# A decoder layer on eight cores: the second batch's depthwise convolution wholly on TensorE

## The diff under test

For batch 1 all 8 blocks are convolved by TensorE: `convolve` does both blocks of a piece, the odd one into the second half of the PSUM bank, and signals once for both. The Silu of the odd blocks reads the bank and adds the bias. The GpSimd and VectorE taps of batch 1 are gone. The taps' diagonals are now made for all 8 blocks, 24 instead of 12 matrices, still by GpSimd and one in each head step of the cross attention, from one step earlier on; those of the even blocks come first, and each batch waits for its own. Batch 0 is convolved as before.

```diff
-    tap_diag = sb("tap_diag", [P, PIECES, 3, P])
+    tap_diag = sb("tap_diag", [P, NF, 3, P])
...
-            u, k = n // 3, n % 3
-            nc.gpsimd.tensor_scalar(tap_diag[:, u, k, :], ident[:, :], taps[:, k, 2 * u:2 * u + 1], 1.0,
+            f, k = (0, 2, 4, 6, 1, 3, 5, 7)[n // 3], n % 3
+            nc.gpsimd.tensor_scalar(tap_diag[:, f, k, :], ident[:, :], taps[:, k, f:f + 1], 1.0,
                                     ALU.mult, ALU.mult).then_inc(diag_done, 1)
...
-            if f % 2 == 0:
+            if b or f % 2 == 0:
                 act.wait_ge(conv_ready.sem, conv_ready.after(b, u + 1))
-                nc.scalar.activation(act_out[:, b, f, :], conv_bank[u % 2][:, 0:T], ACT.Silu,
+                nc.scalar.activation(act_out[:, b, f, :], conv_bank[u % 2][:, T * (f % 2):T * (f % 2) + T], ACT.Silu,
                                      bias=conv_bias[:, f:f + 1]).then_inc(silu_done.sem, 1)
...
             pe.wait_ge(h_done.sem, h_done.after(b, u + 1))
+            if u == 0:
+                pe.wait_ge(diag_done, 3 * PIECES * (b + 1))
             if b == 0 and u == 0:
-                pe.wait_ge(diag_done, 3 * PIECES)
...
             if u >= 2 or b:
 
-                pe.wait_ge(silu_done.sem, silu_done.after(b, 2 * u - 3))
-            for k in range(3):
-                last = mm(conv_bank[u % 2][:, 0:T], tap_diag[:, u, k, :], h[:, 2 * u, k:k + T],
-                          start=(k == 0), stop=(k == 2))
+                pe.wait_ge(silu_done.sem, silu_done.after(b, 2 * u - 2 if b else 2 * u - 3))
+            for f in (2 * u, 2 * u + 1)[:1 + b]:
+                at = slice(T * (f % 2), T * (f % 2) + T)
+                for k in range(3):
+                    last = mm(conv_bank[u % 2][:, at], tap_diag[:, f, k, :], h[:, f, k:k + T],
+                              start=(k == 0), stop=(k == 2))
             last.then_inc(conv_ready.sem, 1)
...
-                    n = 16 * b + h - 9
-                    if 0 <= n < 12:
+                    n = 16 * b + h - 8
+                    if 0 <= n < 24:
                         diagonal(n)
...
             reciprocal_deviation(1)
-            for u in range(4):
-                first_tap(1, u)
             scale_act(0)
...
             scales(0)
-            other_taps(1, 0)
             scale_h(1, 2)
-            other_taps(1, 1)
             scale_h(1, 3)
-            other_taps(1, 2)
-            other_taps(1, 3)
             largest_of_first(1)
             largest(1)
```

## The program it belongs to

```python
x = x + attn(layernorm(x), W_in, b_in, W_out, b_out)      # 16 heads of 64, rotary, causal
x = x + xattn(layernorm(x), ctx, ctx, Wq, ..., bo)        # 16 heads of 16
x = x + ffn(layernorm(x), w1, conv_w, conv_b, w2)         # x: (16, 256, 256)

def ffn(x, w1, conv_w, conv_b, w2):
    h = bit_linear(x, w1)                                  # 256 -> 1024
    h = depthwise_conv1d(h.transpose(0, 2, 1), conv_w, conv_b)   # 3 taps along the sequence, padding 1
    h = silu(h.transpose(0, 2, 1))
    return bit_linear(h, w2)                               # 1024 -> 256

def bit_linear(x, w):      # activations to 8 bits by each token's largest value, weights to -1, 0, 1
    return einsum('bsd,hd->bsh', act_quant(x), weight_quant(w))
```

## Where the time went without the edit

| | |
|---|---|
| time, median of 3 runs | 272.78 us (269.38 to 273.09) |
| the profiled execution | 269.22 us |
| its span on the slowest core | 267.1 us (the eight: 263.2 to 267.1) |
| TensorE matmul busy | 237.1 us (89%) |
| VectorE busy | 193.1 us (72%) |
| ScalarE busy | 152.6 us (57%) |
| GpSimd busy | 131.3 us (49%) |
| granted TensorE clock, mean of this core | 0.955 |

### One profiled run, no edit

How to read it: one execution, slowest core, us unless ns; L and a number is a source line. 1 busy time by engine, 2 the same in 40 slices (tenths; PEclk the granted TensorE clock), 3 DMA queues, 4 the chain that set the end, 5 groups by cost and what they waited for, 6 DMA issues and landing times. The chain is left out here.

```text
span 267.1 us, 4732 instructions; the slowest of 8 cores (263.2 to 267.1 us)
## 1 busy us (share of the span) xinstructions
PE 237.1 (89%) x1572; PEld 185.0 (69%) x1572; DVE 193.1 (72%) x390; ACT 152.6 (57%) x444; POOL 131.3 (49%) x211
## 2 busy tenths in 40 slices
PE   0977599999999999999999999999999999969273
PEld 0966477888887777667778777767766565958162
DVE  1649999547999763675664776554568787899976
ACT  3456447538876755766655586696668673644000
POOL 1047444245777542643544375465968555105321
PEclk9999977759999999999999999999999999999869
DMA  6993025898005685860000028000000000000002
GB/s 190 251 314 114 0 58 128 191 203 210 4 0 118 142 207 127 222 146 11 0 0 4 0 12 281 27 0 2 1 2 1 0 2 0 0 2 0 0 2 79
DMA packets 11495, 20.39 MB, mean 76 GB/s; under 512 B 2704, under 2 KB 7568, under 8 KB 11472
## 3 DMA queue, kind: packets, MB, share of 16 engines
q1 hardware_dynamic: 11472, 20.10, 29.8%
HBM read 10.39 MB, written 0.52 MB: 41 GB/s over the span
## 5 line engine op out<-in xcount | busy, mean ns | idle before, releaser
L1030 POOL TENSOR_SCALAR x_prob<-x_prob,x_rden 128x256 f32<-128x256 f32 x64 | 30.9, 495 | 26.2 <-DVE x_rden L1217 25.6
L411 POOL TENSOR_SCALAR s_prob<-s_prob,s_rden 128x128 f32<-128x128 f32 x32 | 18.1, 564 | 33.6 <-DVE s_rden L615 33.6
L403 POOL TENSOR_TENSOR s_rotated<-s_rotated,s_rot_b 128x512 f32<-128x512 f32 x16 | 22.8, 1425 | 19.5 <-DVE s_rotated L583 11.1
L606 DVE TENSOR_REDUCE s_nmax<-score 128x3 f32<-128x384 f32 x32 | 17.6, 550 | 12.0 <-PE score L749 11.9
L671 PE MATMUL pair<-s_xt_hi,s_wqk_hi 128*128 128x256 f32 x64 | 20.8, 325 | 5.0 <-ACT s_qk_biased L457 4.9
L1125 ACT ACTIVATE x_prob<-score,x_nmax 128x256 f32<-128x256 f32 x44 | 20.6, 480 | 5.9 <-DVE x_nmax L1212 5.7
L1351 PE MATMUL turned<-ident,x_prob 128*128 128x128 f32 x128 | 20.6, 285 | 0.7 <-ACT x_prob_t L1118 0.5
L746 PE MATMUL score<-s_k_high,s_q_stack 64*128 64x128 f32 (+1 forms) x56 | 20.4, 364 | 0.0
L672 PE MATMUL pair<-s_xt_lo,s_wqk_hi 128*128 128x256 f32 x64 | 19.3, 301 | 0.0
L673 PE MATMUL pair<-s_xt_hi,s_wqk_lo 128*128 128x256 f32 x64 | 19.2, 299 | 0.0
L583 DVE TENSOR_TENSOR s_rotated<-s_qk_biased,s_tables 128x512 f32<-128x512 f32 x16 | 18.8, 1173 | 0.0
(11 more groups left out here) (227 smaller groups left out, 744.1 us busy)
## 6 DMA issues: line engine op xcount, KB each, us to landing
s_k_cross<-s_halves SPq DMA_DIRECT2D x28, 128.0 KB, 2.4
s_q_stack<-s_halves SPq DMA_DIRECT2D x28, 128.0 KB, 2.4
f_w_in<-f_w SPq DMA_DIRECT2D x2, 1024.0 KB, 8.6
s_k_high<-s_halves SPq DMA_DIRECT2D x14, 128.0 KB, 2.4
raw_weights<-a_w_qk SPq DMA_DIRECT2D x2, 512.0 KB, 5.0
s_v_tok<-a_w_v SPq DMA_DIRECT2D x2, 512.0 KB, 12.1
raw_weights<-a_w_o SPq DMA_DIRECT2D x2, 512.0 KB, 11.6
s_tables<-rope SPq DMA_DIRECT2D x1, 768.0 KB, 13.3
```

The source lines that it names most:

```text
L403: nc.gpsimd.tensor_tensor(rotated[:, n % 3, :, :], rotated[:, n % 3, :, :], rot_b[:, n % 2, :, :], ALU.add).then_inc(rotated_done.sem, 1)
L411: nc.gpsimd.tensor_scalar(pr[:, 0:P], pr[:, 0:P], rden[:, h % 4, 0:1], 1.0, ALU.mult, ALU.mult)
L606: nc.vector.tensor_reduce(nmax3[:, t % 4, :], s_bank[t % 2][:, 0:TRI].rearrange("p (n k) -> p n k", k=P), axis=AX.X, op=ALU.max, negate=Tr ...
L1030: last = nc.gpsimd.tensor_scalar(pr, pr, rden[:, h % 4, q:q + 1], 1.0, ALU.mult, ALU.mult)
```

## Measured

Run time went up by 0.67%.

The changed kernel takes 271.63 us (median of 20 runs) where the kernel before takes 269.89 us in as many. The ratio is 1.0067 with a 95% interval of 1.0043 to 1.0092: 1.8 us slower, within 1.2 to 2.5 us. Forecast was a time 0.3 us under the kernel before.

The account below looks back on a forecast made before the run. VectorE held the end before; TensorE's doubled convolution would take its place as the bottleneck. Terms: +0.8 - 1.2 = -0.4 us, with 0.2 us allowed for the diagonals; predicted 272.5 us, range 268.9 to 274.4.

Parts of the forecast that it names:

- Twelve more diagonals, 0.37 us each; I allow 0.2 us: Cross attention: twelve more GpSimd diagonals of 0.37 us each cost 0.2 us, as TensorE hardly waits for GpSimd there.
- The prediction's own way to slower: Cross attention: diagonals delay GpSimd's normalised probabilities 1 to 2 us, TensorE waits, the clock brings nothing back; about 275 us.
- The doubled convolution was forecast at full clock: Second batch's feed-forward: 48 passes instead of 24 add 5.5 us on TensorE, moving the convolution's end from 246.7 to 252.2.
- TensorE's gap of 1.9 us: Inside 236 to 240 us: a gap of about 1.9 us left TensorE's clock at 1.00.
- the forecast was 0.4 us less: Last stage: last maximum 0.8 us later, 1.2 us back behind it; sum -0.4 us.
- the prediction's terms: Whole kernel: +0.8 us before the last maximum, 1.2 us back behind it, 0.2 us allowed for the diagonals.
- The last maximum was forecast 0.8 us later: Second batch's end: convolution ends at 252.2, two activations of 0.47 us follow, VectorE's last maximum starts at about 253.2.
- The 1.2 us that come back behind the maximum: Maximum to row: TensorE's filler matmuls run later, the clock stays up, 3.3 us becomes about 2.1.
- a VectorE tap was long beside GpSimd's multiplication: Second batch's odd blocks: one VectorE operation took 4192 ns, usually about 480, while GpSimd multiplied 128x1792; VectorE's stall goes.

## Afterwards

### Why the prediction was wrong

**The main cause.** The changed kernel is 0.67% slower, 1.8 us, because it makes twelve more diagonal matrices on GpSimd during the cross attention. With only twelve instead of 24, and all of the doubled convolution kept, it took 269.93 us against 269.70 for the kernel before (ratio 0.9961, 0.9914 to 1.0007), where the full change has 1.0067 (1.0043 to 1.0092). The first part of the cost is shown directly: the stretch from the first exponential of the cross attention to its last output grows from 85.0 to 85.8 us on every core. The second part goes by TensorE's clock. In the profile of the changed kernel the granted clock falls to 0.50 in the first piece of the doubled convolution on 6 of 8 cores. That piece takes 4.44 us instead of 2.76, and TensorE is what the end waits for. From the last cross output to the end most cores take 36.83 us instead of 35.86. Together that is 0.8 + 1.0 = 1.8 us. That the diagonals make this fall frequent rests on counts of cores, below, and is less firm than the first part.

**"Twelve more diagonals, 0.37 us each; I allow 0.2 us" was the step that failed first.** It measured 0.78 us. The argument was that TensorE hardly waits for GpSimd in the cross attention. TensorE was the wrong engine to ask. GpSimd also makes the reciprocal deviation of the first batch, three of the new diagonals stood right ahead of it, and VectorE, which takes its work in order, waited 0.7 us for it, where before it did not wait at all. TensorE then waited 0.7 us for a copy by VectorE, and not at all before. VectorE's next reciprocal of the probabilities came 0.7 to 0.8 us late on every core and the lateness stayed the same to the end of the cross attention, so nearly all of the 0.78 us is this one link. With the twelve diagonals moved behind the reciprocal deviation that wait was gone, but the stretch was still 85.5 us, since the diagonals, two at a time, now brought GpSimd's work beside two VectorE operations, and these took 0.31 us instead of 0.17, and 1.57 instead of 1.22. The prediction's own way to slower was near this one but not the same: it had GpSimd's probabilities late and not the reciprocal deviation, nothing back from the clock, and 275 us.

**The doubled convolution was forecast at full clock. This term failed too, and by more.** The prediction added 5.5 us to the convolution's end; at full clock it was 5.2 us (from 17.97 to 23.16 us behind the last cross output), and with the fall 6.9 us (24.84). It had seen TensorE's gap of 1.9 us ahead of the first piece and a clock of 1.00 around it, on one core of eight, and took it that such a gap leaves the clock up. On another core of the same profile the clock fell to 0.50 right behind that gap. There it did no harm, since VectorE and not TensorE set the end. The doubled convolution is what made the same fall cost something.

**The sizes of the two.** From the last cross output to the end the forecast was 0.4 us less, and it was 1.0 us more: 1.4 us. The diagonals were 0.6 us more than allowed. Together that is the 2.0 us between the forecast, 0.3 us under the kernel before, and 1.7 us over it. The clock accounts for the 1.4. With filler matmuls, whose results nobody reads, put into the changed kernel's TensorE gap ahead of the first piece, two cores had no fall in this stretch and took 35.19 us, 0.7 under the kernel before. Two smaller things: the prediction's terms add up to 0.2 us less and not 0.3. And its 272.5 us started from 272.78, the median of three runs of the kernel before, where twenty give 269.89; that it lies within 0.9 us of the 271.63 measured is luck.

**The last maximum was forecast 0.8 us later.** It was 0.4 us later on cores without the fall (24.07 against 23.66 us behind the cross output) and 2.1 us later with it (25.75).

**The 1.2 us that come back behind the maximum came.** From its start to VectorE's multiplication by the row it was 6.05 us and is 4.93, and the clock reads 1.00 there instead of 0.50. But on the two cores of the changed kernel where the clock did not fall in the convolution it fell later, in the second product: from that multiplication to the end those took 7.0 and 7.2 us instead of 6.15. So a core without the early fall gained 0.6 to 0.8 us by it and not the 1.68 us of the piece.

**That a VectorE tap was long beside GpSimd's multiplication was read rightly, and it was worth more than the prediction made of it.** In the kernel before one tap took 4192 ns beside a GpSimd multiplication of 4132 ns. With that multiplication made to wait for the taps and nothing else changed, the kernel before took 265.80 us, 1.8% less (ratio 0.9824, 0.9763 to 0.9886). So the change removes a stall of about 4 us and puts 5.2 us of convolution in its place. The prediction saw the stall in the row and took it as what the change would remove, not as a collision that a wait on the other engine undoes.

The Trainium skill, GPSIMD Engine Reference, section 1 (Specifications), says that GpSimd shares its SBUF interfaces with VectorE, with contention for VectorE instructions that have two SBUF inputs or run in a 2-port perf mode. The traces agree: the tap, which reads two SBUF tensors, took 4192 ns beside the multiplication, and the maximum over four blocks, which reads one, took 1.95 us beside it and 1.89 without.

**What stays open.** How the twelve diagonals make the clock fall is not shown. In all kernels without the filler the first piece starts 11.72 to 11.76 us behind the last cross output, on all cores but two, where the clock fell even earlier. So the reason is to be looked for further ahead, and the shift of 0.8 us is the nearest one. The counts go with it: the clock fell at the first piece on 13 of 16 cores of the two kernels whose cross attention stretch is 85.8 us and that have no filler (the changed one, and the kernel before with only the twelve diagonals added), on 2 of 8 with the diagonals moved (85.5 us), and on 2 of 24 of the three at 85.0 us. These are one profile for each kernel. The spans of the other executions bear out the frequent falls where only the diagonals were added. For the changed kernel they leave 0.3 us to the falls, with a standard error of 0.2, where its profile and that of the same kernel with twelve diagonals would give 0.6. They do not bear out the 2 of 8: with the diagonals moved the kernel is as slow as the changed one (271.56 and 271.63 us), and its profile says that it should not be. A shift without other work, such as idle time ahead of the last stage, was not tried. The Trainium skill, TensorE: Matmul & The Clock Gate, Part 1, says that the activity watch behind the clock runs freely and does not start again with a kernel; by it a shift alone, with equal work and equal gaps, can change whether the clock falls. The trace agrees as far as it goes: in the changed kernel with twelve diagonals the same gap of 1.85 us was followed by 2.76 us on seven cores and 4.44 on one, in one profile.

### What to carry to other kernels

Before work is added to an engine that looks idle, list everything that it makes for others, small links such as a reciprocal deviation too, and ask what each of them would delay: here three operations of 0.37 us ahead of one small result cost 0.7 us on VectorE, which works in order, and on TensorE behind it. Where one instruction of a group takes as long as a neighbour's instruction beside it (4192 ns by 4132), try first to order the two apart; that gave 1.8% here, where moving the work to a third engine lost 0.7%. Read the granted clock on all cores before a gap is called harmless, and ask anew whether a fall matters once the change makes TensorE the last to finish.

### What the runs showed of the hardware

- A lower clock can make a kernel faster. In the kernel before, on one core, a fall to 0.50 in the convolution delays the row of inverses, GpSimd's multiplication misses VectorE's taps, and the last stretch is 32.93 us instead of 35.86. With only the twelve diagonals added to it, seven cores of the profile went that way and the kernel was 0.66% faster in spite of 0.78 us more cross attention.
- A VectorE tap with two SBUF inputs is not slowed beside a GpSimd multiplication but held for nearly all of it: 4192 ns by 4132, and about 480 alone. A reduction with one input passed (1.95 us beside it, 1.89 without). A scaling of 128x2048 with one input passed less well: it took 1.57 us where a GpSimd addition ran beside its first 0.48 us, and 1.22 us otherwise.
- An equal gap of TensorE, 1.85 us, is followed by a fall on some cores and not on others, and the share was 2 of 24 in three kernels and 13 of 16 in two whose cross attention was 0.8 us longer, in one profile each. Why is open.
